# An audio tower of five stages on one core: value products in halves, slice sums over all heads at once, copies moved between engines, wider expert tiles

## The edit

In the first attention the value products of sequence b-2, before in three parts (heads 0-1, 2-3, 4-7) with score groups 2-3 and 4 between them, are now in two (0-3, 4-7) around groups 2-4. In the slices stage one product pair of 512 columns over all heads gives the transposed slice sums directly; the transposes of slices are gone; the inverse is made on ScalarE as exp(-ln(x)); the output bias is an eighth in each `OW` head row; the copy of `VO` is ScalarE's; the orders of all three engines change. In the windows the copies of q and v go from VectorE to ScalarE, the values move to the bank of the outputs, `x` has a bank of its own, and the output bias is a 65th weight row. In the experts' stage tiles of 24 partitions become 128, zero beyond the 24.

```diff
                     def step(b, u, there):
                         if there(-2):
-                            weighted_values(b - 2, u, range(0, 2))
+                            weighted_values(b - 2, u, range(0, H // 2))
                         if there(1):
-                            scores(b + 1, 1 - u, range(2, 4))
+                            scores(b + 1, 1 - u, range(2, NB))
                         if there(-2):
-                            weighted_values(b - 2, u, range(2, 4))
-                        if there(1):
-                            scores(b + 1, 1 - u, range(4, NB))
-                        if there(-2):
-                            weighted_values(b - 2, u, range(4, H))
+                            weighted_values(b - 2, u, range(H // 2, H))
...
-                        for hp in range(HP):
-                            for t in range(TT):
-                                last = t_.matmul(psum[:, SLICE_BANK, hp * D1:(hp + 1) * D1],
-                                                 Wn[:, u, t, 2 * hp:2 * hp + 2, :].rearrange("p h g -> p (h g)"),
-                                                 xn[:, u, t, :], start=(t == 0), stop=(t == TT - 1))
-                        last.then_inc(at["slices"].sem, 1)
-
-                    def transpose_slices(b, u):
-                        after(pe, "slices_sb", b)
-                        after(pe, "wT_sb", b)
-                        wait_apart(pe)
-                        for hp in range(HP):
-                            last = t_.transpose(psum[0:D1, ST_BANK, hp * P:(hp + 1) * P], ST[:, u, hp, :], ident)
-                        last.then_inc(at["stT"].sem, 1)
...
+                    def slices(b, u, t):
+                        if t == 0:
+                            after(pe, "mixT_sb", b, 1)
+                            after(pe, "wn", b)
+                        done = t_.matmul(psum[:, SLICE_BANK, :], xn[:, u, t, :], Wn[:, u, t].rearrange("p h g -> p (h g)"),
+                                         start=(t == 0), stop=(t == TT - 1))
+                        if t == TT - 1:
+                            done.then_inc(at["slices"].sem, 1)
...
                     def step(b, u, there):
-                        if there(1):
-                            transpose_x(b + 1, 1 - u)
                         if there(-1):
                             scores(b - 1, 1 - u)
                         if there(1):
                             logits(b + 1, 1 - u)
                         if there(0):
-                            slices(b, u)
+                            transpose_weights(b, u)
                         if there(-1):
                             transpose_attention(b - 1, 1 - u)
+                        if there(0):
+                            slices(b, u, 0)
                         if there(-1):
                             attended(b - 1, 1 - u)
                         if there(0):
-                            transpose_slices(b, u)
+                            slices(b, u, 1)
                         if there(-1):
                             rows_out(b - 1, 1 - u)
+                        if there(2):
+                            transpose_x(b + 2, u)
                         if there(0):
                             mix(b, u)
 
...
                         if there(0):
-                            after(act, "stT", b)
+                            after(act, "slices", b)
+                            after(act, "stT_sb", b, 2)
+                            a.activation(slice_inv[:, u], psum[D:P, SLICE_BANK, :], ACT.Ln,
+                                         bias=small_eps[D:P, 0:1]).then_inc(at["slice_log"].sem, 1)
+                            after(act, "slice_log", b)
+                            a.activation(slice_inv[:, u], slice_inv[:, u], ACT.Exp, scale=-1.0).then_inc(at["slice_inv"].sem, 1)
+                            after(act, "slice_inv", b)
                             after(act, "scores", b, 2)
-                            a.activation(stT[0:D1, u].rearrange("p h g -> p (h g)"), psum[0:D1, ST_BANK, :],
-                                         ACT.Copy).then_inc(at["stT_sb"].sem, 1)
+                            a.activation(stT[D:D1, u].rearrange("p h g -> p (h g)"), slice_inv[0:1, u], ACT.Identity,
+                                         bias=1.0, scale=-1e-5).then_inc(at["stT_one"].sem, 1)
+                        if there(2):
+                            after(act, "xT", b + 2)
+                            after(act, "logits", b + 2, 2)
+                            a.activation(xT[0:D, u], psum[0:D, X_BANK, 0:ROWS], ACT.Copy).then_inc(at["xT_sb"].sem, 1)
                         if there(0):
                             after(act, "mix", b)
                             a.activation(mixT[0:D1, u].rearrange("p h g -> p (h g)"), psum[0:D1, MIX_BANK, :],
                                          ACT.Copy, scale=D ** -0.5).then_inc(at["mixT_sb"].sem, 1)
+                        if there(0):
+                            after(act, "vo", b)
+                            after(act, "ow", b, 2)
+                            a.activation(VO[0:G, u].rearrange("p h g -> p (h g)"), psum[0:G, VO_BANK, :],
+                                         ACT.Copy).then_inc(at["vo_sb"].sem, 1)
                     pipeline(act, step, 2, 1)
 
...
                     def slice_means(b, u):
-                        st = Steps(dve, mean_steps, 2, b)
-                        after(dve, "slices", b)
-                        after(dve, "stT", b, 2)
-                        sl = psum[:, SLICE_BANK, 0:HP * D1].rearrange("p (h d) -> p h d", h=HP)
-                        st.link(v.tensor_scalar(slice_inv[:, u], sl[:, :, D], 1e-5, None, ALU.add))
-                        st.link(v.reciprocal(slice_inv[:, u], slice_inv[:, u]))
-                        v.tensor_tensor(ST[:, u], sl, bcast(slice_inv[:, u, :, None], [P, HP, D1]),
-                                        ALU.mult).then_inc(at["slices_sb"].sem, 1)
-
-                    def keep_vo(b, u):
-                        after(dve, "vo", b)
-                        after(dve, "ow", b, 2)
-                        v.tensor_copy(VO[0:G, u].rearrange("p h g -> p (h g)"), psum[0:G, VO_BANK, :]).then_inc(at["vo_sb"].sem, 1)
+                        after(dve, "slice_inv", b)
+                        after(dve, "scores", b, 2)
+                        v.tensor_tensor(stT[0:D, u].rearrange("p h g -> p (h g)"), psum[0:D, SLICE_BANK, :], slice_inv[:, u],
+                                        ALU.mult).then_inc(at["stT_sb"].sem, 1)
...
-                        v.tensor_copy(OW[:, u].rearrange("p h g -> p (h g)"), psum[:, SCORE_BANK, 0:HP * D]).then_inc(at["ow_sb"].sem, 1)
+                        v.tensor_tensor(OW[:, u], psum[:, SCORE_BANK, 0:HP * D].rearrange("p (h g) -> p h g", h=HP),
+                                        bcast(out_b[:, None, :], [P, HP, D]), ALU.add).then_inc(at["ow_sb"].sem, 1)
...
-                        st = Steps(dve, row_steps, 1, b)
-                        st.link(v.tensor_tensor(seq_rows(h_all, b), seq_rows(h_all, b),
-                                                bcast(w("fout_b")[:, None, :], [P, TT, D]), ALU.add))
...
                             attention(b - 1, 1 - u)
                         if there(1):
                             less_top(b + 1, 1 - u)
+                        if there(-1):
+                            keep_ow(b - 1, 1 - u)
+                        if there(-2):
+                            measured(b - 2, u)
+                        if there(2):
+                            normalised(b + 2, u)
                         if there(0):
                             slice_means(b, u)
-                        if there(-1):
-                            keep_ow(b - 1, 1 - u)
                         if there(1):
                             weight_sums(b + 1, 1 - u)
-                        if there(2):
-                            normalised(b + 2, u)
                         if there(-1):
                             added(b - 1, 1 - u)
-                        if there(-1):
-                            measured(b - 1, 1 - u)
-                        if there(0):
-                            keep_vo(b, u)
-                    pipeline(dve, step, 2, 1)
+                    pipeline(dve, step, 2, 2)
...
                     def step(b, u, there):
                         if there(0):
                             scores(b, u)
+                        if there(-2):
+                            transpose_heads(b - 2, u, there(0))
                         if there(1):
-                            qkv(b + 1, 1 - u)
-                        if there(-2):
-                            transpose_heads(b - 2, u)
+                            qkv(b + 1, 1 - u, there(-2))
+                        if there(-1):
+                            transpose_attention(b - 1, 1 - u)
                         if there(2):
-                            transpose_x(b + 2, u, there(-2))
```

(158 more changed lines are left out.)

28 lines of the change are left out of this document (7 added, 21 removed).

## What the kernel has to compute

```python
h = tok(x)                       # patches @ W, layer norm
h = h + attn0(layernorm(h))      # 8 heads; causal; scores scaled by a distance effect
h = h + ffn0(layernorm(h))       # slices, below
h = h + attn1(layernorm(h))      # windows of 64 rows, 8 heads, relative bias
h = h + moe(layernorm(h))        # 8 experts, top 2

# attn0, per head
p_ = softmax(mask(q @ k.T / sqrt(dk))); dist = sqrt(clip((p_.sum() - cumsum(p_)) * pos, 0))
p = softmax(mask(scores * clip(exp(dist * gamma), 1e-5, 1e5))); out = p @ v @ out_w.T + out_b

# ffn0, per head: w [N,G], fx [N,64]
w = softmax((x_mid @ W_slice + b_slice) / temp)
token = (fx.T @ w).T / (w.sum(0)[:, None] + 1e-5)       # [G,64]
a = softmax(token @ W_q @ (token @ W_k).T * 64**-0.5); out = w @ (a @ (token @ W_v))
ffn0 = concat(out) @ W_out + b_out

# attn1, per window and head
out = softmax(q @ k.T * 8**-0.5 + rel) @ v;  attn1 = concat(out) @ w_proj.T + b_proj

# moe
out = tokens + sum over e of combine[:, e] * (gelu(tokens @ w1[e] + b1[e]) @ w2[e] + b2[e])
```

## Where the time went without the edit

| What | Value |
| --- | --- |
| three runs | 1033.95, 1035.11, 1032.94 us |
| profiled execution, its own time / span | 1037.84 / 1036.1 us |
| busy: PE, weight loads, DVE, ACT, POOL | 790.9, 648.8, 776.0, 525.7, 112.8 us |
| first attention, 150 to 430 us: PE, DVE, ACT busy, granted clock | 196.65, 244.46, 241.08 us, 0.87 |
| slices, 460 to 630 us: PE, DVE, ACT busy, granted clock | 122.80, 112.44, 51.79 us, 0.85 |
| 660 to 860 us (slices, then windows): PE, DVE, ACT busy, granted clock | 159.78, 157.16, 68.82 us, 0.91 |
| experts, 860 to 1036 us: PE, DVE, ACT busy, granted clock | 152.49, 102.25, 51.27 us, 0.75 |
| one sequence, first attention (starts of L897) | 298.64 to 320.20 us |
| one sequence, slices (starts of L1275) | 599.89 to 612.12 us |
| two sequences, windows (starts of L1536) | 788.88, 796.96, 805.43 us |
| one sequence, experts (starts of PE's first L1672) | 950.53 to 957.67 us |

### Its profile

One profiled execution on the slowest core, in us unless ns is written; L12 is line 12 of the kernel. 1 busy time (PEld: TensorE's weight loads), 2 busy tenths in 40 slices (PEclk: granted clock), 3 DMA queues, 4 the chain that ended last, 5 costly groups with the idle time before them and its releaser, 6 DMA issues. The chain is left out here.

```text
span 1036.1 us, 18652 instructions
## 1 busy us (share of the span) xinstructions
PE 790.9 (76%) x5658; PEld 648.8 (63%) x5670; DVE 776.0 (75%) x2476; ACT 525.7 (51%) x1196; POOL 112.8 (11%) x96
## 2 busy tenths in 40 slices
PE   8888536766767677676448899998678787599997
PEld 5776435656766667665327777777445565477776
DVE  5777667989988999873558888888378888556563
ACT  2555377888988899874014333334133343233222
POOL 2111000000000000000001121111054444000000
PEclk8999867988898988988569999999789898778777
DMA  4313000000000000000000000000000000000001
GB/s 138 112 37 153 6 5 3 7 7 7 5 5 5 8 7 6 3 6 1 1 1 1 1 0 0 0 0 1 1 1 0 0 0 2 0 1 1 0 0 41
DMA packets 54328, 14.86 MB, mean 14 GB/s; under 512 B 51088, under 2 KB 53264, under 8 KB 53392
## 3 DMA queue, kind: packets, MB, share of 16 engines
q1 hardware_dynamic: 54288, 14.37, 5.7%
HBM read 6.89 MB, written 1.05 MB: 8 GB/s over the span
## 5 line engine op out<-in xcount | busy, mean ns | idle before, releaser
L717 PE MATMUL psum<-QK,Qd 128*128 (+12 forms) x512 | 100.6, 355 | 57.0 <-DVE top L878 54.8
L717 PEld LDWEIGHTS psum<-QK,Qd 128*128 128x128 f32 x512 | 95.1, 234 | 68.3 <-DVE top L878 41.8
L745 PE MATMUL psum<-PT,Vm 128*128 128x128 f32 (+1 forms) x512 | 101.1, 352 | 9.3 <-issue 7.1
L1214 POOL TENSOR_TENSOR Wn<-Wn,winv 128x1024 f32<-128x1024 f32 x16 | 32.0, 2002 | 574.9 <-DVE winv L1252 574.9
L790 ACT ACTIVATE Ex<-S,top 128x256 f32<-128x256 f32 (+15 forms) x256 | 81.9, 396 | 23.5 <-DVE top L878 23.4
L878 DVE CUSTOM_DVE_ANT_0 S<-psum,causal 128x256 f32<-128x256 f32 (+15 forms) x256 | 61.4, 296 | 42.5 <-PE psum L717 37.0
L745 PEld LDWEIGHTS psum<-PT,Vm 128*128 128x128 f32 x512 | 80.9, 207 | 16.0 <-issue 10.2
L800 ACT ACTIVATE Ex<-Ex,scale 128x256 f32<-128x256 f32 (+15 forms) x256 | 78.1, 398 | 11.3 <-DVE Ex L897 11.3
L887 DVE TENSOR_TENSOR_SCAN Ex<-tables_sb,Ex 128x2176 f32<-128x2176 f32 x16 | 75.0, 4685 | 5.4 <-ACT Ex L790 5.4
L729 PE MATMUL psum<-W,S 128*128 128x128 f32 x384 | 58.8, 314 | 5.3 <-ACT PT L833 2.9
L729 PEld LDWEIGHTS psum<-W,S 128*128 128x128 f32 x384 | 53.7, 167 | 7.1 <-issue 3.1
(11 more groups left out here) (287 smaller groups left out, 1836.4 us busy)
## 6 DMA issues: line engine op xcount, KB each, us to landing
tables_sb<-tables SPq DMA_DIRECT2D x1, 2176.0 KB, 8.5
chunks<-x_chunks SPq DMA_DIRECT2D x16, 128.5 KB, 2.1
Qd<-S SPq DMA_DIRECT2D x2, 1024.0 KB, 4.9
Vm<-S SPq DMA_DIRECT2D x2, 1024.0 KB, 4.5
Qd<-QK SPq DMA_DIRECT2D x128, 8.0 KB
W<-weights SPq DMA_DIRECT2D x1, 1842.0 KB, 12.6
Vm<-V SPq DMA_DIRECT2D x32, 32.0 KB, 2.3
out<-h_all SPq DMA_DIRECT2D x1, 1024.0 KB, 3.9
```

What stands on the lines that cost most here:

```text
L717: last = t_.matmul(psum[:, (u * NB + n) % 2, at:at + SPAN[j]], Qd[:, u, j].rearrange("p h q -> p (h q)"), QK[:, bass.ds(b * ROWS, SPAN[j]) ...
L745: last = t_.matmul(psum[:, 6 + u, kb * P:ROWS], vm[kb], mine, start=(h == 0 and kb == 0), stop=(h == H - 1 and kb == 0), skip_group_check= ...
```

## A guess before measuring

VectorE, TensorE and ScalarE were taken to share the load in turns, each stage running at one sequence's period. Gains of 9, 12, 15 and 3 us summed to 39; less unseen waits, 1,000 us, range 982 to 1,022.

## On the chip

The kernel now needs 7.8% less time.

The changed kernel takes 953.12 us in the median of four runs (951.53 to 955.75), the kernel before 1034.47 us in the median of four; the ratio is 0.9218 (0.9195 to 0.9242). The profiled execution took 953.28 us and has a span of 951.5 us.

A forecast was written before the change was run, and what follows sets the result against it.

The forecast's parts named there:

- the price of the narrow matmuls: Experts: wider tiles move no more columns, zeroing costs 1 us, fuller matmuls may lift the 0.75 clock; 3 us gain.
- a loop through the mix, the scores, the softmax, the top, the exponential and the new ScalarE steps: Slices: about 11.4 us long against a period of 12.2, so only 0.8 us per sequence, 12 us in all.
- VectorE was nearly full before: Slices: VectorE nearly fills the 12.2 us period; the moved multiply and VO copy bring it to about 9 us.
- TensorE's own loop: Windows: with 1.4 us of copies off VectorE, this loop limits at about 7.3 us of 8.3; 15 us gain.
- 0.6 us per sequence: First attention: value products end about this much earlier and ScalarE gains it; 9 us in all.
- the fuller engine of this loop: First attention: ScalarE is fuller, so it gains the earlier end of the value products, 9 us.
- The way to a slower kernel: Slices and windows: longer ScalarE paths lengthen loops by 0.8 us per sequence beyond VectorE's savings; 1,046 us, slower given 0.05.
- The 5 us that were taken off for unseen waits: Whole kernel: some of the 39 us sum will be lost to waits not seen, so 1,000 us was forecast.

## Looking back

### Why the prediction was wrong

The forecast was 1,000 us with a range of 982 to 1,022; the kernel takes 953.12. Its direction was right, and all four stages gained, but each gain was sized too small, one of them by a factor of seven. The main cause of the outcome is that four separate parts each shorten their own stage, by nearly the same amount. Each put alone into the kernel before (1035.90 us), they bring 17.7 us (value products in two halves), 19.8 (slices), 23.0 (windows) and 22.4 (experts), together 82.9 against the 81.4 measured for all four. Within the noise of the runs they neither overlap nor depend on each other.

**Experts: the term that failed, 3 us counted, 22.4 measured.** The step that failed is the price of the narrow matmuls. The prediction said that wider tiles move no more columns and that fuller matmuls may lift the clock, and counted 3 us for it. With the tiles of 24 partitions widened to 128, zeroed ahead of the stage, and nothing else changed, the kernel took 1013.52 us against 1035.90. There are two causes. The first wasn't in the prediction: TensorE loses 0.11 to 0.15 us each time a matmul on 24 rows follows one on 128 or the reverse, six times per sequence. At full clock a sequence took 7.14 us with the narrow tiles, 6.80 with the spread product alone widened (four changes left) and 6.38 with all widened, about 0.75 us in all. The time is lost around the 24-row groups: the spread product's own four records take 0.60 us with 24 rows and with 128. Whether it belongs to the change of rows itself no run shows apart, as fewer 24-row groups and fewer changes went together. The Trainium skill, TensorEngine Tiling (Array Packing), section Key Properties, says that changing the tiling mode, not just the tile, drains TensorE; by that rule, if 24 rows run as a tile of 32, which no row here shows, a loss at each change is what one would see, and the rows agree with it at 0.11 to 0.15 us.

The second is the clock, the other 0.55 us or so per sequence. With narrow tiles the stage ran at a granted clock of 0.76, between the levels of 1.2 and 2.4 GHz, and the mean sequence took 7.69 us. Widening the spread product alone brought 0.92, widening all 0.95. The clock did not fall for want of work in the records. Each sequence at full clock has one wait of about 1.2 us, with narrow tiles and with wide ones: TensorE was busy for 5.9 us of 7.1 with narrow tiles, for 50.2 of 61.2 with the spread product widened and for 51.4 of 63.8 with all of them. The last two kept a clock of 1.00 over nine and ten sequences; the narrow one lost it every sequence or two, once at 937.9 us, after a stretch at full clock from 934.7 us on and without a wait since 925 us:

```profile
933.79 1.01 PE L1660 MATMUL psum<-cTh,expand_sb 24*128 24x256 bf16 x4
934.73 1.10 PE L1669 MATMUL psum<-W,Hd 128*128 128x64 f32 x8
...
937.64 0.38 PE L1645 MATMUL psum<-W,Cs 128*24 128x128 f32 x2
937.86 3.41 PE L1652 MATMUL psum<-moe_xT,W 128*128 128x256 f32 x8
...
952.62 1.89 PE L1652 MATMUL psum<-moe_xT,W 128*128 128x256 f32 x8
```

The eight hidden products at 937.86 us take 3.41 us at the lower clock, 1.89 at the full one. At the lower clock the records are longer and fill the wait, so the stage's high busy share before (122.0 us of 135.5) is in part an effect of the clock. Two stretches of it without any wait:

```profile
931.60:939.00 7.40, 7.40 (x43) 5.52 (x42) 3.83 (x23) 1.82 (x5) 0.00 (x0) 0.73 0.01 3
939.00:946.40 7.40, 7.40 (x42) 5.65 (x41) 4.50 (x22) 2.41 (x7) 0.00 (x0) 0.73 0.00 0
```

The Trainium skill, TensorE: Matmul & The Clock Gate, section What's actually happening, says that the gate is set by how busy the engine has recently been. Busy time as the trace records it does not tell the kernels apart here, and the measurement decides; that fewer rows count for less would reconcile the two, which these runs suggest and don't show. A rival, that the stage inherits its clock from the stages before, fell: with the slices or the windows alone in the new form the clock was 0.79 and the stage at most 2 us shorter.

**Slices: the loop is there, undersized, 12 us counted, 19.8 measured.** The prediction took a loop through the mix, the scores, the softmax, the top, the exponential and the new ScalarE steps to be 11.4 us long. The loop is there, and VectorE does wait 1.0 us for the scores in it, but it takes 10.9 us: 5.95 from the start of the softmax to the end of the exponential of `Wn`, 2.2 to the mix, 2.75 to the next softmax. The loop was put 0.5 us too long, fifteen times. TensorE is nearly full beside it, busy for 10.4 of the 10.9 us against 10.9 of 12.2 before, so how much of the gain is its lighter list and how much the loop is not shown.

It also set beside this that VectorE was nearly full before and lost 1.5 us in a multiply next to GpSimd's product. The two lines in the timeline before:

```profile
607.65 2.04 POOL L1214 TENSOR_TENSOR Wn<-Wn,winv 128x1024 f32<-128x1024 f32 x1 [10.18 <-DVE winv L1252]
...
608.07 1.77 DVE L384 TENSOR_TENSOR ffn_xn<-ffn_xn,rstd 128x128 f32<-128x128 f32 x1
```

The multiply ends 0.15 us after GpSimd does, and takes 0.29 us elsewhere. The Trainium skill, SBUF — State Buffer, section SBUF: two separate sides, says that a VectorE operation with two SBUF inputs and a GpSimd operation that reads SBUF take a shared pair of ports for the whole instruction, while the other blocks; the trace agrees. But of that loss most was off the path: with the normalisation alone moved to an earlier place in VectorE's order, the multiply took 0.29 us and the period went from 12.22 to 11.9 us. The kernel took 1025.93 us against 1037.41, 11.5 us less. The fifteen periods account for 4 to 5 of these, and where the rest was gained stays open. The 14 to 20 us expected of that move were too many. The other 1.0 us of period comes from the new products, copies and orders together, which were not split.

**Windows: undersized, 15 us counted, 23.0 measured.** TensorE's own loop was put at 7.3 us per sequence; the period is 6.8, with TensorE busy for 6.2 of them. That agrees with the step that TensorE's order becomes the limit once the copies have left VectorE, though the copies, the banks and the new orders were not tried apart. TensorE no longer waits for q on VectorE (8.2 us in all over 80 us of the windows before, none after), and its granted clock in the stage rises from 0.85 to 0.93; the score product's records take 642 ns in the mean against 803. The prediction left that clock out, and what it is worth apart from the shorter loop is not shown.

**Attention: right place, undersized, 9 us counted, 17.7 measured.** The gain was taken as 0.6 us per sequence, the earlier end of the value products. That wait of ScalarE's did shrink by 0.56 us. Missed was that ScalarE also waited less for the score groups, 0.56 us in a sequence against 1.15: in the steady part the period fell by 0.9 us (21.5 to 20.6). Three periods of the kernel before took 24.3, 23.2 and 23.1 us; the same three take 21.8, 20.7 and 20.7 in the changed one. The prediction called ScalarE the fuller engine of this loop; over the stage VectorE was busy slightly longer, 280.9 us against 277.4 of 324.5.

**The rival and the discount.** The way to a slower kernel, that longer ScalarE paths lengthen the loops, did not happen. ScalarE was busy for only 65 us of 182 in the slices and took 24 us more; its new steps do lie on the loop, but the loop with them is 10.9 us, under the old period of 12.2. The 5 us that were taken off for unseen waits went the wrong way.

### What to carry to other kernels

Count how often TensorE changes between matmuls of few and of all rows, and try zero-padded operands: they cost no columns, and here gave 22 us through the changes and the granted clock. Take a stage's gain from its measured period, and when TensorE is busy all the time at a mean clock under 1, price both levels of it, since a small change may move it from one to the other. An engine that is full, or an instruction that is six times too long, is worth only what the loop of handovers leaves: taking away 1.5 us of VectorE time per sequence brought 0.3 us of period.

### What the runs showed of the hardware that was not expected

A change between 24-row and 128-row matmuls costs 0.11 to 0.15 us (7.14, 6.80 and 6.38 us per sequence with six, four and no changes, all at full clock). Four bfloat16 matmul records of 256 columns per sequence, on 128 rows, of which 104 are zero, moved the stage's granted clock from 0.76 to 0.92, though TensorE's busy share at full clock hardly differs (5.9 of 7.1 us narrow, 50.2 of 61.2 with these records wide). The narrow kernel's clock fell at 937.9 us though TensorE had not waited since 925 us.
